# Moving a quarter of the PSUM evacuation copies of two attention stages from ScalarE to VectorE

## The diff under test

The copy of unit 1 is made by VectorE instead of ScalarE in layer 2 always, and in layer 1 (`thin`) in the quads 1 and 2 of a sequence. It stays with ScalarE in layer 0 (`late_first`) and in quad 0 of layer 1. Units 0 and 2 stay with ScalarE and unit 3 with VectorE everywhere.

```diff
     def copier(self, q, j):
 
-        return "act" if j < 3 else "dve"
+        return "act" if j % 2 == 0 or (j == 1 and (self.late_first or (self.thin and q % self.quads == 0))) else "dve"
```

## The program it belongs to

```python
scores = q @ k.T * scale            # 256 x 256; layer 1 adds a bias for each head
attn = softmax(scores + causal_mask)
out = attn @ v                      # heads of 8 (layer 1) or 16 (layer 2) values
x = x + concat(out) @ Wo
```

## Baseline

| what | value |
|---|---|
| time before, median of 3 runs | 2693.58 us (2693.32 to 2698.68) |
| profiled execution: time, span | 2698.68 us, 2696.9 us |
| granted TensorE clock, mean | 0.94 of full speed (1.00 in the stretches below) |
| layer 1 attention, 699 to 799 us: busy PE, DVE, ACT, POOL | 93.31, 85.60, 75.12, 70.42 us of 100 |
| layer 2 attention, 1198 to 1298 us: busy PE, DVE, ACT, POOL | 98.60, 81.31, 73.96, 81.39 us of 100 |
| layer 1: PEld at the value products (L804) waits, "issue" | 31.5 us in 200 |
| layer 1: ScalarE's copy (L1043) waits for the transposes (L784) | 14.2 us in 200 |

### Its profile

The page is one execution under the profiler, slowest core; times in us unless marked ns, Lnnn a source line. Parts: engine busy times, 40 slices in busy tenths (PEclk is TensorE's granted clock), DMA queues, the critical chain, the costliest instruction groups (busy, mean ns, idle before and its releaser), DMA issues. The chain is left out here.

```text
span 2696.9 us, 72182 instructions
## 1 busy us (share of the span) xinstructions
PE 2321.5 (86%) x21404; PEld 1819.3 (67%) x21404; DVE 1825.7 (68%) x8013; ACT 1442.7 (53%) x3445; POOL 1354.2 (50%) x1540
## 2 busy tenths in 40 slices
PE   7999999795999925889998889678978999999986
PEld 5777777363676625767776677567766777777755
DVE  4777776563888843568887599846646677777746
ACT  2445444222777713567775466445546666666614
POOL 4778776001777724368885455423314455544501
PEclk8999999796999967899998999899989999999978
DMA  2000000322000014600001000000000000000001
GB/s 76 3 0 0 0 0 0 85 62 100 3 0 0 0 65 137 189 2 1 0 0 41 2 1 0 0 2 1 0 24 1 2 0 0 0 0 0 0 1 32
DMA packets 44039, 55.98 MB, mean 21 GB/s; under 512 B 6800, under 2 KB 29417, under 8 KB 43564
## 3 DMA queue, kind: packets, MB, share of 16 engines
q1 hardware_dynamic: 41580, 49.37, 6.3%
q0 software_dynamic: 2304, 4.79, 0.5%
HBM read 47.11 MB, written 9.74 MB: 21 GB/s over the span
## 5 line engine op out<-in xcount | busy, mean ns | idle before, releaser
L1110 POOL TENSOR_TENSOR a_sm<-a_sm,a_top 128x512 f32<-128x512 f32 x512 | 521.0, 1042 | 170.7 <-DVE a_top L908 170.6
L908 DVE CUSTOM_DVE_ANT_0 a_sm<-bank,cst 128x128 f32<-128x128 f32 (+1 forms) x1024 | 296.8, 353 | 101.8 <-PE bank L770 84.1
L1033 ACT ACTIVATE a_pr<-a_sm 128x512 f32<-128x512 f32 x512 | 310.3, 629 | 78.7 <-PE bank L784 47.9
L1043 ACT ACTIVATE a_pt<-bank 128x512 f32<-128x512 f32 x432 | 240.5, 591 | 143.4 <-PE bank L784 140.6
L2935 POOL TENSOR_TENSOR a_pr<-a_sm,a_rden 128x512 f32<-128x512 f32 x192 | 197.2, 1049 | 228.3 <-DVE a_rden L2721 227.8
L784 PE MATMUL bank<-cst,a_pr 128*128 128x128 f32 x2304 | 308.2, 277 | 0.6 <-ACT a_pt L1043 0.2
L784 PEld LDWEIGHTS bank<-cst,a_pr 128*128 128x128 f32 x2304 | 257.8, 142 | 31.7 <-issue 20.6
L804 PEld LDWEIGHTS bank<-a_pt,a_v 128*32 128x32 f32 x4608 | 119.1, 110 | 110.8 <-issue 89.3
L2695 DVE CUSTOM_DVE_ANT_0 a_sm<-bank,cst 128x256 f32<-128x256 f32 (+1 forms) x512 | 149.9, 353 | 52.4 <-PE bank L2579 45.2
L804 PE MATMUL bank<-a_pt,a_v 128*32 128x128 f32 x4608 | 156.5, 276 | 29.3 <-issue 22.0
L908 DVE CUSTOM_DVE_ANT_0 a_sm<-bank,a_bias 128x256 f32<-128x256 f32 (+1 forms) x512 | 146.2, 354 | 30.7 <-PE bank L770 28.5
(11 more groups left out here) (492 smaller groups left out, 5937.8 us busy)
## 6 DMA issues: line engine op xcount, KB each, us to landing
f_w<-in_l_w SPq DMA_DIRECT2D x40, 256.0 KB, 3.3
f_spread<-gate_rows SPq DMA_DIRECT2D x16, 512.0 KB, 6.8
W<-in_l_w SPq DMA_DIRECT2D x2, 2048.0 KB, 9.7
x_sorted<-in_l_blank SPq DMA_DIRECT2D x4, 660.0 KB, 7.6
f_xin<-x_sorted SPq DMA_DIRECT2D x10, 264.0 KB
X<-in_x SPq DMA_DIRECT2D x4, 512.0 KB, 7.5
a_bias<-bias_rows SPq DMA_DIRECT2D x1, 2048.0 KB, 7.8
X<-y_rows SPq DMA_DIRECT2D x8, 256.0 KB, 4.9
```

What stands on the lines that cost most here:

```text
L908: ins = dve.tensor_tensor_reduce(sm[j][:, m * kw:(m + 1) * kw], sbank[j][:, m * kw:(m + 1) * kw], mk, 1.0, 3.0e38, ALU.add, ALU.min, top[: ...
L1033: act.activation(pr[j][:, :], sm[j][:, :], ACT.Exp, scale=-1.0).then_inc(S["probs"], 1)
L1043: act.activation(pt[j][:, :], tbank[j % 2][:, :], ACT.Copy).then_inc(S[f"turned_out{j}"], 1)
L1110: pool.tensor_tensor(whole, whole, top[:, qt, a:a + m].unsqueeze(2).to_broadcast([P, m, kw]), ALU.subtract).then_inc(S["shifted"], 1)
```

## On the chip

The kernel now needs 0.94% more time.

The kernel after the change takes 2720.26 us (median of 4 runs, 2719.12 to 2722.84) against 2694.36 us before (4 runs, 2693.32 to 2698.68): 25.9 us slower, ratio 1.0094 with a 95% interval of 1.0077 to 1.0112.

A forecast was written before the change was run, and what follows sets the result against it. The prediction took the copy's place in VectorE's in-order queue, not busy time, as what counts: 2693.6 us plus 13 (about 10 in layer 1, 3 in layer 2) gave about 2706 us, between 2682 and 2724, slower at 0.58.

The forecast's parts named there:

- busy time is not the cost: Layers 1 and 2: ScalarE loses about 47 us of busy time, VectorE gains about 55 us; neither sum lies on the path.
- The size of the delay: VectorE between masks of units 1 and 2: layer 1 waits 1.2 us, copies 0.7; layer 2 about 0.5 and 0.7.
- layer 1: Layer 1's attention: most of a 1.9 us delay is hidden in the slot; 0.6 us lost per sequence, about 10 us.
- the slack of layer 2: Layer 2, last mask to next scores: 1.6 us of slack, so 0.2 us lost per sequence, about 3 us.
- The other side: Layer 1: ScalarE finishes the third copy sooner, closing the 1.15 us gap; up to 18 us gained, about 2676 us; faster 0.24.

## Afterwards

### Why the prediction had the right direction and half the size

The forecast was slower, 2706 us, from 12 or 13 us of loss: 10 us in layer 1's attention and 3 us in layer 2's. Measured were 2720.26 us, +25.9 us, from +13.1 us in layer 1 and +13.6 us in layer 2.

A unit is one PSUM bank of scores. A slot of the program handles four units, and a sequence has three slots. In each slot VectorE masks the four new units, and between the masks of units 1 and 2 it now copies unit 1 of the slot before, whose transposes TensorE makes meanwhile.

**The main cause.** VectorE executes its instructions in the order written. The moved copy stands between the masks of units 1 and 2, where the transposes that it reads are not finished yet, so VectorE stands for about 0.5 us and then copies for 0.69 us, and everything behind it comes 1.1 to 1.3 us later: the masks of units 2 and 3, the product that normalises an earlier output, GpSimd's shifts. In layer 2 this is more than the slack, 0.88 us from the end of that product to the next scores; in 200 us of layer 1 TensorE's waits ahead of the value products fell from 12.9 to 2.8 us, but new waits of 15.9 us came up ahead of the scores. With the same copy placed one mask later, so that it finds its data ready, the two stages took only 0.7 and 1.1 us more than before, instead of 13.1 and 13.6 us (the kernel 5.0 instead of 25.9 us). With a copy of the same size and kind at the same place, but without the wait, the kernel was not measurably slower (+0.9 us, ratio 1.0005, 0.9996 to 1.0015). With the wait alone, and all copies left on ScalarE, it was 11.8 us slower. So the wait is what turns the copy into a loss: the copy's own 0.69 us can be hidden when they come alone, and about half of the 25.9 us is lost only where they come on top of the wait. The Trainium skill says the same of the queue, on the page "PSUM — Partial Sum Buffer", in the section "Engine vs sequencer instructions": the queues of ScalarE, VectorE and GpSimd are strictly first in, first out. The trace agrees: VectorE idles 0.42 to 0.57 us ahead of the copy while the scores of unit 2, which the next mask reads, are there. That the transposes share two banks, and could be held by a later copy, is no cause: they waited for VectorE's copies once, for 0.2 us, in both stages after the change.

**Right: busy time is not the cost.** The forecast set aside that VectorE gains some 55 us of busy time and ScalarE loses some 47 us. 80 useless copies of the same size at the same places, which wait for nothing, gave VectorE that work, and the kernel was not measurably slower.

**The size of the delay: right in layer 2, too high in layer 1.** In layer 2 about 0.5 us of waiting and 0.7 us of copying were forecast, and the slot shown after the change has 0.57 and 0.69 us. In layer 1 they were 1.2 and 0.7 us, and the slot after the change has 0.42 and 0.69 us, 1.1 instead of 1.9 us. The wait was measured between masks and transposes of the kernel before. There the value products, which TensorE makes ahead of the transposes, begin 2.28 us after the scores of the slot; after the change it is 1.34 us, as the scores are late and the value products wait less, and so the transposes come sooner after the masks.

**Nearly right: layer 1.** 0.6 us per sequence were estimated, 13.1 / 16 = 0.82 us came out. The 1.15 us for which TensorE stood ahead of the value products did absorb part of the delay (0.20 us in the slot shown after the change), as the forecast had it, while a new stall of 0.72 us came up ahead of the scores. The forecast named no wait by which the loss would come, and the 0.6 us stood on a delay of 1.9 us that was 1.1 us, so that they came near is in part luck.

**Wrong: the slack of layer 2, the step that failed.** It was taken as 1.6 us, from the end of the last mask to the next scores, against 0.7 + 0.5 us, and so only 0.2 us per sequence were charged, 3 us in all. 13.6 / 16 = 0.85 us were lost. The last mask is not what the next scores wait for last. Behind it VectorE has the reciprocal and the normalising product, which reads a score bank and must end before the scores of the next quad overwrite it. That product ended 0.88 us ahead of the scores, and this was the slack; 1.26 us went in. Two of the three slots of a sequence have such a product, and with the copy moved in these alone layer 2 lost 7.3 us.

**Missed, too: the third slot.** It has no normalising product, and with the copy moved there alone layer 2 still lost 6.0 us, 0.38 us per sequence. As its timeline reads, the late mask delays there GpSimd's shift, ScalarE's exponential and copy of the keys, GpSimd's spread of the keys, its shifts in the next slot and in the end ScalarE's third copy, for which the value products wait. GpSimd was 81% busy in this layer before and passed about 0.5 us on. With all 48 copies of the layer moved the value products wait no longer than before (2.4 against 2.8 us in 200 us), and the scores wait 7.8 us for the normalising product; by which way this slot costs its share then is not shown.

**The other side did not come.** The rival was that ScalarE, freed of one copy ahead of its exponentials, would close the 1.15 us gap. Its exponentials were held by GpSimd's shifts instead: ScalarE's waits for them (L1033 on L1110) rose from 0.8 to 29.3 us in the 200 us from 699 in layer 1, since the shifts wait for masks that come later. Nor did the relief pay with the copy one mask later, where VectorE no longer stands: the value products waited for 8.0 instead of 12.9 us in 200 us, but layer 1 took 271.4 us against 270.7 us.

**Open.** With the copy one mask later the two stages were only 1.8 us longer, but the median was 5.0 us above the kernel before (interval 2.7 to 7.8 us); where the other 3 us lie was not found.

### What to carry to other kernels

Before work is moved to an engine with idle time, look up where its new place stands in that engine's order and whether its input is ready there: what waits at the head of an in-order queue delays everything behind it. Measure the slack from the last thing that the critical engine really waits for, which may be a buffer's reader some instructions behind the obvious one, and follow the delayed results through every engine that takes them. Here 80 copies of 0.69 us cost 5 us in all one mask later, and 26 us where they stood and had to wait.

### What the runs showed of the hardware that was not expected

VectorE's copy of 128x512 f32 out of PSUM took 692 ns in the mean before and 685 ns after, ScalarE's 591 and 589 ns. Adding 80 copies to VectorE while ScalarE kept its own (78 of them in the trace, 684 to 690 ns each) left ScalarE's at 590 ns and slowed the kernel by nothing that could be measured, so no contention over PSUM shows here. From the cycle table of the page "VectorE: DVE Perf Modes" of the Trainium skill (section "The TRN2 errata — SBUF-src ops pay a fixed extra latency per instruction") one would estimate (120 + 512) / 0.96 = 658 ns and (172 + 512) / 1.2 = 570 ns for the two; the rows above are 4 to 5% and 3 to 4% longer, and the measurement decides.
